# Softmax denominators by four sums of four chunks, one pair of each added by an accumulating DMA

## The chip, the core and the metric

The kernel runs on one core of one Trainium2 chip. The time is that of one execution on the device, in microseconds (us); lower is better. Its engines are TensorE (PE; its weight loads are PEld), VectorE (DVE), ScalarE (ACT), GpSimd (POOL) and SyncE (SP, which issues the DMAs of the kernel before).

## The reference

One transformer block on x of 1 x 2048 x 512, in float32: multi-query attention with 16 query heads of 32, one key and one value head, rotary positions, then a linear layer, each between layer norms and with a residual.

```python
qkv = x @ w_attn.T                      # q: 16 heads of 32, k and v: one head of 32
q = q * cos + _rotate(q) * sin
k = k * cos + _rotate(k) * sin
scores = jnp.einsum('bhqd,bkd->bhqk', q, k) * HEAD_DIM ** (-0.5)
attn = jax.nn.softmax(scores, axis=-1)
out = jnp.einsum('bhqk,bkd->bhqd', attn, v)
...
x = x + _layernorm(attn_ref(_layernorm(x)) )
x = x + _layernorm(_layernorm(x) @ (weight * scale_weight[:, None]).T + bias)
```

## The kernel before

The first stage (tiles of 128 rows) normalizes x, makes q, k and v, rotates and transposes them. The last stage, after the attention, does the output projection, the norms and the linear layer, tile by tile.

Between them lies the attention. The work is cut into 16 groups (`g`), each of 512 queries of four heads, and each group into 16 steps (`c`), one for every chunk of 128 keys. A step on TensorE, in the order of the code at L920 to L939: score products for heads 0 and 1 (`scores`, L888, into one of two banks `s_ps`), a weighted sum of an earlier chunk (`weighted_sum`, L897: four heads, eight matmul records), now and then a total (`total`, L908), score products for heads 2 and 3, then the step's max units (`fill_slot`, `max_unit`, L816: four matmuls each, into one of two rooms `mx_ps`). ScalarE takes each score bank, applies the exponential (L578) and writes 128 x 512 of `probs`, a ring of eight slots of 128 x 2048, one slot for each chunk. Group 15 uses three wider rooms for its scores and one exponential for two heads (L572); it has no max units.

The max units are for the next group: 32 per group, each 1024 scores wide, reduced by VectorE (L663) into `max_part`. A table (`SLOTS`, from `PACE` and `FIRST_PACE`) says how many units each step has; `PACE` is `[2, 2, 2, 0, 2, 2, 2, 3, 2, 3, 2, 2, 2, 2, 2, 2]`, and the first eleven steps of group 0 have three (the last two). At step 10 VectorE forms the negated maximum, at step 12 it is transposed on TensorE (`turn_max`), split by VectorE, and SP puts it into the query operand (`fill_max`, then `fill` for a later group).

The denominators: POOL adds the chunks of `probs` in six sums (`add_chunks`, L324 and L329), of three, three, three, three, two and two chunks, each into one of two buffers `chunk_sum`. That is ten adds of 128 x 2048 per group. TensorE multiplies each finished sum by ones into `den_ps` (`total`), six times per group, the last two in steps 0 and 2 of the next group, the others in steps 7, 9, 12 and 15. VectorE inverts `den_ps` in one instruction (`invert`, L715, step 2), multiplies it by the weighted sums (`scale_att`, step 3), ScalarE rounds the result and VectorE takes the rest (`split_att`, step 5); `att_ready` then lets the next group's first total into `den_ps`. In group 15 POOL makes sums 0, 2 and 4 and VectorE sums 1, 3 and 5.

What orders the work: semaphores between engines, and program order on each. `room_free` (L552) holds ScalarE's first write of a slot until the weighted sum and the chunk sum of the chunk eight before have been done. `total` waits for its sum (`wait_sums`). `fill_slot` waits until the room, used two units before, has been reduced. SP waits for a late sum of group 15 (L400) before the loads of the last stage.

Of the kernel before, what the change touches and what calls it, by code (L numbers as in the profile page):

```python
# [31 lines left out]
QB = 512  # L32
# [18 lines left out]

SUM_ENDS = [2, 5, 8, 11, 13, 15]
SUMS = len(SUM_ENDS)
SUM_STARTS = [0] + [end + 1 for end in SUM_ENDS[:-1]]
TRIPLES = sum(end - start == 2 for start, end in zip(SUM_STARTS, SUM_ENDS))
assert SUM_ENDS[-1] == KC - 1 and SUMS % 2 == 0

# [3 lines left out]
PV_NEW = {3: [0, 1], **{c: [c - 2] for c in range(4, KC)}}  # L61
TOTAL_OLD = {0: [4], 2: [5]}
TOTAL_NEW = {7: [0], 9: [1], 12: [2], 15: [3]}
PACE = [2, 2, 2, 0, 2, 2, 2, 3, 2, 3, 2, 2, 2, 2, 2, 2]
FIRST_PACE = [3, 3, 3, 3, 3, 3, 3, 3, 3, 3, 2]
MAX_END = 10
TURN_STEP = 12
TAKE_STEP = 2
SCALE_STEP = 3
SPLIT_STEP = 5  # L70
assert sum(PACE) == UNITS and sum(FIRST_PACE) == UNITS and len(FIRST_PACE) == MAX_END + 1

# [30 lines left out]
def build(nc, x, w_qkv_t, w_out_t, w_ffn_t, ffn_scale, ffn_bias, cos, sin, eye, out):  # L103
# [3 lines left out]
    with ExitStack() as ctx:  # L107
# [6 lines left out]
        def sem(name):  # L114
            return ctx.enter_context(nc.semaphore(name))
# [113 lines left out]
        pv_done = sem("pv_done")  # L229
        two_summed = sem("two_summed")  # L230
        chunks_summed = sem("chunks_summed")
        last_two_summed = sem("last_two_summed")
        last_summed = sem("last_summed")
# [52 lines left out]

        def sum_of(c):

            return next(i for i, end in enumerate(SUM_ENDS) if c <= end)

        def unit_at(g, k):
# [16 lines left out]

        def wait_sums(eng, g, i):

            if g == NG - 1:
                wait(eng, chunks_summed, g * SUMS + i // 2 + 1)
                wait(eng, last_summed, (i + 1) // 2)
            else:
                wait(eng, chunks_summed, g * SUMS + i + 1)

        def add_chunks(eng, on, g, i, two, whole, triples):

            start, end = SUM_STARTS[i], SUM_ENDS[i]
            at = chunk_sum[:, i % 2, :]  # L320
            ring = [(g * KC + c) % PRING for c in range(start, end + 1)]
            eng.wait_ge(exp_done, HG * (g * KC + start + 2))
            wait(eng, den_done, g * SUMS + i - 1)
            first = on.tensor_tensor(at, probs[:, ring[0], :], probs[:, ring[1], :], ALU.add)  # L324
            if len(ring) == 3:
                first.then_inc(two, 1)
                eng.wait_ge(two, triples + 1)
                eng.wait_ge(exp_done, HG * (g * KC + end + 1))
                on.tensor_tensor(at, at, probs[:, ring[2], :], ALU.add).then_inc(whole, 1)  # L329
            else:  # L330
                first.then_inc(whole, 1)

# [12 lines left out]
        def _(sp):  # L345
# [52 lines left out]

            sp.wait_ge(pv_done, NG * KC - TAIL)
            wait_sums(sp, NG - 1, sum_of(KC - TAIL - 1))  # L400
            sp.dma_start(bias_b[:], ffn_bias.partition_broadcast(P)).then_inc(bias_loaded, 16)

# [22 lines left out]
        def _(pool):  # L425
# [29 lines left out]
            pool.wait_ge(q_turned, TILES)  # L455
            for g in range(NG):
                triples = 0
                for i in range(0, SUMS, 2 if g == NG - 1 else 1):
                    add_chunks(pool, nc.gpsimd, g, i, two_summed, chunks_summed, g * TRIPLES + triples)
                    triples += SUM_ENDS[i] - SUM_STARTS[i] == 2  # L460

# [21 lines left out]
        def _(act):  # L483
# [131 lines left out]
        def _(dve):  # L615
# [96 lines left out]

            def invert(g):
                dve.wait_ge(den_done, (g + 1) * SUMS)
                nc.vector.reciprocal(den_ps[:], den_ps[:]).then_inc(den_inv, 1)  # L715

            def scale_att(g):
                dve.wait_ge(den_inv, g + 1)
                dve.wait_ge(o_taken, g + 1)
                nc.vector.tensor_tensor(den_ps[:], den_ps[:], o_sb[:], ALU.mult).then_inc(att_whole, 1)  # L720
# [68 lines left out]
        def _(pe):  # L789
# [221 lines left out]
```

## Time and profile before

| | us |
|---|---|
| median of 3 runs (1179.42 to 1181.01) | 1180.42 |
| the profiled execution | 1181.31 |
| its span, first to last instruction | 1179.5 |
| TensorE busy in the span | 1096.3 |
| VectorE, ScalarE, POOL busy | 842.5, 677.0, 788.8 |

The granted clock of TensorE was full but for two slices around 100 to 150 us, where it was at half. Matmuls are pipelined, so a busy TensorE need not be at its peak; starts of consecutive instructions tell more than durations. The releaser in brackets is what ended an idle time. The issue of a DMA isn't counted as busy.

### The profile page before, as it was taken

What the parts mean: (1) busy time and instruction counts of PE and PEld (TensorE: products, weight loads), DVE (VectorE), ACT (ScalarE), POOL (GpSimd) and SP (SyncE); (2) the same over time, 40 slices, a digit from 0 to 9 for tenths busy, and PEclk for the clock granted to TensorE, in tenths of its full rate; (3) what the DMA queues carried; (4) which work ended last, traced back from release to release, by engine and by line L of the source; (5) the groups of instructions that cost most, each with busy time, mean ns of one, the idle gap of its engine ahead of it and who ended that gap; (6) DMA issues with size and microseconds to landing.
All of it is one profiled execution on the core that took longest, in us unless ns stands there. A gap on an engine that the chain in (4) does not pass through costs nothing.

```text
span 1179.5 us, 15863 instructions
## 1 busy us (share of the span) xinstructions
PE 1096.3 (93%) x5856; PEld 581.7 (49%) x5856; DVE 842.5 (71%) x1002; ACT 677.0 (57%) x1241; POOL 788.8 (67%) x231
## 2 busy tenths in 40 slices
PE   6999689999999999999999999999999999898996
PEld 5984334444444444444444444444444444236884
DVE  6989566767676767677777677777777777237775
ACT  5540345656565656565656656565656565684664
POOL 2351356878787868696969686868787878761443
PEclk9995599999999999999999999999999999999999
DMA  4250000000000000000010101010101000016541
GB/s 141 74 151 1 1 1 13 16 13 16 17 12 19 10 17 12 23 6 23 6 27 1 27 3 28 1 28 1 28 1 28 1 1 1 1 38 183 165 140 53
DMA packets 36469, 39.15 MB, mean 33 GB/s; under 512 B 5040, under 2 KB 22064, under 8 KB 36400
## 3 DMA queue, kind: packets, MB, share of 16 engines
q1 hardware_dynamic: 36400, 38.23, 11.2%
q8 instruction: 43, 0.70, 0.3%
q14 instruction: 26, 0.21, 0.1%
HBM read 12.78 MB, written 4.19 MB: 14 GB/s over the span
## 4 chain that ended last, share of the span: by engine, by line
PE 83%; DVE 9%; issue 4%; ACT 2%; POOL 1%; DMA 1%; SPq 0%; POOLq 0%; DVEq 0%; ACTq 0%
PE s_ps L888 25%; PE o_ps L897 21%; PE mx_ps L816 18%; PE mx_ps L803 8%; PE den_ps L908 7%; DVE max_part L663 4%; DVE max_part L642 3%; ACT probs L578 1%; PE mx_ps L888 1%; PE s_ps L793 1%; POOL o_t L476 1%; PE o_ps L793 1%; DMA x_in<-x 1%; DVE neg_hi L658 0%; DVE neg_lo L660 0%
## 5 line engine op out<-in xcount | busy, mean ns | idle before, releaser
L578 ACT ACTIVATE probs<-s_ps 128x512 f32<-128x512 f32 x960 | 521.0, 594 | 357.5 <-PE s_ps L888 355.7
L663 DVE TENSOR_REDUCE max_part<-mx_ps 128x1 f32<-128x1024 f32 x480 | 562.6, 1216 | 228.4 <-PE mx_ps L816 227.9
L324 POOL TENSOR_TENSOR chunk_sum<-probs 128x2048 f32<-128x2048 f32 x93 | 426.5, 4586 | 250.9 <-ACT probs L578 236.9
L888 PE MATMUL s_ps<-q_op,k_op 98*128 98x512 f32 x980 | 352.8, 439 | 13.6 <-ACT probs L578 10.2
L816 PE MATMUL mx_ps<-k_op,q_op 96*128 96x512 f32 x1004 | 300.1, 415 | 36.3 <-DVE max_part L663 31.4
L888 PEld LDWEIGHTS s_ps<-q_op,k_op 98*128 98x128 f32 x980 | 166.7, 189 | 283.2 <-ACT probs L578 259.1
L329 POOL TENSOR_TENSOR chunk_sum<-chunk_sum,probs 128x2048 f32<-128x2048 f32 x62 | 283.3, 4570 | 6.9 <-ACT probs L578 1.2
L897 PE MATMUL o_ps<-probs,v_sb 128*32 128x512 f32 x2048 | 271.2, 607 | 0.8 <-ACT o_sb L544 0.7
L816 PEld LDWEIGHTS mx_ps<-k_op,q_op 96*128 96x128 f32 x1004 | 188.6, 195 | 110.1 <-DVE max_part L663 48.6
L908 PE MATMUL den_ps<-chunk_sum,ones 128*32 128x512 f32 x768 | 100.3, 594 | 0.5 <-DVE chunk_sum L324 0.5
L897 PEld LDWEIGHTS o_ps<-probs,v_sb 128*32 128x32 f32 x2048 | 42.1, 108 | 78.7 <-issue 75.5
L715 DVE RECIPROCAL den_ps<-den_ps 128x512 f32<-128x512 f32 x16 | 53.7, 3356 | 17.3 <-PE den_ps L908 17.3
L438 POOL TENSOR_TENSOR q_rot<-rot_a,rot_b 128x512 f32<-128x512 f32 x16 | 20.7, 1294 | 55.7 <-DVE rot_b L704 55.7
L908 PEld LDWEIGHTS den_ps<-chunk_sum,ones 128*32 128x32 f32 x768 | 23.3, 110 | 53.1 <-issue 52.5
L803 PE MATMUL mx_ps<-wout_hi,att_t 128*128 128x512 f32 x128 | 45.0, 414 | 3.2 <-ACT yn L498 3.2
L471 POOL TENSOR_TENSOR x<-xe_in,yn 128x512 f32<-128x512 f32 x16 | 20.7, 1291 | 40.2 <-ACT yn L498 40.2
L476 POOL TENSOR_TENSOR o_t<-x,zn 128x512 f32<-128x512 f32 x16 | 20.5, 1280 | 34.0 <-ACT zn L498 34.0
L803 PE MATMUL mx_ps<-wqkv_hi,xT_hi 128*128 128x288 f32 x128 | 39.8, 311 | 0.3 <-DVE wqkv_lo L619 0.3
L493 ACT ACTIVATE sd<-mv,eps 128x1 f32<-128x1 f32 x64 | 18.8, 293 | 35.6 <-DVE mv L624 35.0
L803 PE MATMUL mx_ps<-wqkv_hi,xT_lo 128*128 128x288 f32 x128 | 38.3, 299 | 0.0
L803 PE MATMUL mx_ps<-wqkv_lo,xT_hi 128*128 128x288 f32 x128 | 38.3, 299 | 0.0
L803 PEld LDWEIGHTS mx_ps<-wout_hi,att_t 128*128 128x128 f32 x128 | 24.9, 194 | 9.9 <-issue 4.4
(78 smaller groups left out, 738.3 us busy)
## 6 DMA issues: line engine op xcount, KB each, us to landing
q_op<-q_hi SPq DMA_DIRECT2D x128, 64.0 KB, 2.0
x_in<-x SPq DMA_DIRECT2D x16, 256.0 KB, 2.7
q_op<-q_lo SPq DMA_DIRECT2D x64, 64.0 KB, 2.0
att_t<-q_hi SPq DMA_DIRECT2D x16, 256.0 KB, 3.3
att_t<-q_lo SPq DMA_DIRECT2D x16, 256.0 KB, 3.5
xe_in<-x SPq DMA_DIRECT2D x16, 256.0 KB, 2.9
out<-o_t SPq DMA_DIRECT2D x16, 256.0 KB, 2.4
wqkv<-w_qkv_t SPq DMA_DIRECT2D x4, 288.0 KB, 5.3
```

What stands on the lines that cost most here:

```text
L324: first = on.tensor_tensor(at, probs[:, ring[0], :], probs[:, ring[1], :], ALU.add)
L329: on.tensor_tensor(at, at, probs[:, ring[2], :], ALU.add).then_inc(whole, 1)
L476: nc.gpsimd.tensor_tensor(o_t[:, u, :], x1[:, u, :], zn[:, u % 2, :], ALU.add).then_inc(o_ready, 1)
L578: nc.scalar.activation(probs[:, n % PRING, i * QB:(i + 1) * QB], s_ps[:, i % 2, :], ACT.Exp, scale=SCALE).then_inc(exp_done, 1)
L642: nc.vector.tensor_reduce(part_of(0, k), first_room(k), AX.X, ALU.max).then_inc(slot_emptied, 1)
L663: nc.vector.tensor_reduce(part_of(g, k), slot_room(n), AX.X, ALU.max).then_inc(slot_emptied, 1)
L715: nc.vector.reciprocal(den_ps[:], den_ps[:]).then_inc(den_inv, 1)
L803: last = nc.tensor.matmul(dst, lhs(a, k), rhs(b, k), start=(k == 0 and n == 0), stop=(k == KE - 1 and n == 2))
L816: mm = nc.tensor.matmul(room[:, half * QB:(half + 1) * QB], q_op[0:QROWS, g % QBUFS, h, u * P:(u + 1) * P], k_op[0:QROWS, (2 * keys + half ...
L888: nc.tensor.matmul(dst, k_op[:, c * P:(c + 1) * P], q_op[:, b, h, :], start=True, stop=True).then_inc(qk_done, 1)
L897: last = nc.tensor.matmul(o_ps[h * D:(h + 1) * D, :], v_sb[:, c, :], probs[:, (g * KC + c) % PRING, h * QB:(h + 1) * QB], start=(c == 0), ...
L908: last = nc.tensor.matmul(den_ps[h * D:(h + 1) * D, :], ones[:], chunk_sum[:, i % 2, h * QB:(h + 1) * QB], start=(i == 0), stop=(i == SUMS ...
```

## The change

The 16 chunks of a group are summed in four sets of four. Of each set, the second chunk is added onto the first, in place in `probs`, by a DMA that POOL issues (`sum_pair`); POOL adds the third and fourth into `chunk_sum` and then adds the DMA's result (`sum_set`). So there are four totals, in steps 9 and 12 and in steps 2 and 3 of the next group. In group 15 there is no such DMA: POOL makes sets 0 and 2, VectorE sets 1 and 3, with three adds each (`sum_last`). Every step has two max units; in steps with three slots, one is filled ahead of the second pair of scores. The reciprocal comes in four pieces, in steps 3 to 6; scale moves to step 7 and split to step 8.

```diff
-SUM_ENDS = [2, 5, 8, 11, 13, 15]
-SUMS = len(SUM_ENDS)
...
+SET = 4
+SUMS = KC // SET
...
-TOTAL_OLD = {0: [4], 2: [5]}
-TOTAL_NEW = {7: [0], 9: [1], 12: [2], 15: [3]}
-PACE = [2, 2, 2, 0, 2, 2, 2, 3, 2, 3, 2, 2, 2, 2, 2, 2]
+TOTAL_OLD = {2: [2], 3: [3]}
+TOTAL_NEW = {9: [0], 12: [1]}
+PACE = [2] * KC
...
-SCALE_STEP = 3
-SPLIT_STEP = 5
+INVERT_STEPS = [3, 4, 5, 6]
+SCALE_STEP = 7
+SPLIT_STEP = 8
+PIECES = len(INVERT_STEPS)
+PIECE = QB // PIECES
+LATE_SLOTS = 2
...
+        def sum_last(eng, on, i, part, parts, whole):
+            g, at = NG - 1, chunk_sum[:, i % 2, :]
+            eng.wait_ge(den_done, g * SUMS + i - 1)
+            eng.wait_ge(exp_done, HG * (g * KC + SET * i + 2))
+            on.tensor_tensor(at, probs[:, ring(g, SET * i), :], probs[:, ring(g, SET * i + 1), :],
+                             ALU.add).then_inc(part, 1)
...
+            on.tensor_tensor(at, at, probs[:, ring(g, SET * i + 3), :], ALU.add).then_inc(whole, 1)
...
             sp.wait_ge(pv_done, NG * KC - TAIL)
-            wait_sums(sp, NG - 1, sum_of(KC - TAIL - 1))
+            wait_set(sp, NG - 1, (KC - TAIL - 1) // SET)
...
+            def sum_pair(g, i):
+                pool.wait_ge(pv_done, g * KC + SET * i + 1)
+                pool.wait_ge(exp_done, HG * (g * KC + SET * i + 2))
+                nc.gpsimd.dma_start(probs[:, ring(g, SET * i), :], probs[:, ring(g, SET * i + 1), :],
+                                    accum_op=ALU.add).then_inc(pair_summed[i], 16)
+
+            def sum_set(g, i):
+                at = chunk_sum[:, i % 2, :]
+                pool.wait_ge(exp_done, HG * (g * KC + SET * i + 4))
+                wait(pool, den_done, g * SUMS + i - 1)
+                nc.gpsimd.tensor_tensor(at, probs[:, ring(g, SET * i + 2), :], probs[:, ring(g, SET * i + 3), :],
+                                        ALU.add).then_inc(half_summed, 1)
+                pool.wait_ge(half_summed, g * SUMS + i + 1)
+                pool.wait_ge(pair_summed[i], 16 * (g + 1))
+                nc.gpsimd.tensor_tensor(at, at, probs[:, ring(g, SET * i), :], ALU.add).then_inc(set_summed, 1)
+
+            for g in range(NG - 1):
+                for i in range(SUMS):
+                    sum_pair(g, i)
+                    sum_set(g, i)
+            for i in range(0, SUMS, 2):
+                sum_last(pool, nc.gpsimd, i, half_summed, (NG - 1) * SUMS + i, set_summed)
...
-                    wait_sums(act, g, sum_of(c))
+                    if g == NG - 1 or c % SET == 0:
+                        wait_set(act, g, c // SET)
+                    elif c % SET == 1:
+                        act.wait_ge(pair_summed[c // SET], 16 * (g + 1))
+                    else:
+                        act.wait_ge(half_summed, g * SUMS + c // SET + 1)
...
-            def invert(g):
+            def invert(g, i):
+                part = den_ps[:, i * PIECE:(i + 1) * PIECE]
                 dve.wait_ge(den_done, (g + 1) * SUMS)
-                nc.vector.reciprocal(den_ps[:], den_ps[:]).then_inc(den_inv, 1)
+                nc.vector.reciprocal(part, part).then_inc(den_inv, 1)
...
+                    if g > 0 and c in INVERT_STEPS:
+                        invert(g - 1, INVERT_STEPS.index(c))
+                    if g > 0 and c == SCALE_STEP:
+                        scale_att(g - 1)
                     if g > 0 and c == SPLIT_STEP:
                         split_att(g - 1)
                     for i, (to, k) in enumerate(SLOTS[g, c]):
                         reduce_slot(n + i, to, k)
...
+                    if g == NG - 1 and c % (2 * SET) == 2 * SET - 1:
+                        i = c // SET
+                        sum_last(dve, nc.vector, i, last_part_summed, i - 1, last_summed)
...
+                    slots = [(FIRST_SLOT[g, c] + i, to, k) for i, (to, k) in enumerate(SLOTS[g, c])]
+                    late = len(slots) - LATE_SLOTS
                     scores(g, c, 0)
                     scores(g, c, 1)
+                    for n, to, k in slots[:late] if late > 0 else []:
+                        if k is not None:
+                            fill_slot(n, to, k)
...
+                    for n, to, k in slots[:late] if late > 0 else []:
+                        if k is None:
+                            fill_slot(n, to, k)
                     scores(g, c, 2)
                     scores(g, c, 3)
-                    for i, (to, k) in enumerate(SLOTS[g, c]):
-                        fill_slot(FIRST_SLOT[g, c] + i, to, k)
+                    for n, to, k in slots[late:] if late > 0 else slots:
+                        fill_slot(n, to, k)
```

## Rows read from the trace of the kernel before

**Rows 1.** The page, the chain that ended last: shares of the span by line.
```profile
PE s_ps L888 25%; PE o_ps L897 21%; PE mx_ps L816 18%; PE mx_ps L803 8%; PE den_ps L908 7%; DVE max_part L663 4%; DVE max_part L642 3%; ACT probs L578 1%; PE mx_ps L888 1%; PE s_ps L793 1%; POOL o_t L476 1%; PE o_ps L793 1%; DMA x_in<-x 1%; DVE neg_hi L658 0%; DVE neg_lo L660 0%
```

**Rows 2.** Windows: group 0, groups 1 to 13, 14, 15; busy us, clock, DMA.
```profile
core 0: us, PE busy (x) PEld busy (x) DVE busy (x) ACT busy (x) POOL busy (x), PEclk, DMA share, GB/s
125.57:202.78 77.21, 67.41 (x293) 33.55 (x294) 47.83 (x44) 35.89 (x65) 41.10 (x9) 0.84 0.00 1
202.78:961.85 759.07, 727.90 (x3966) 346.41 (x3965) 554.40 (x495) 464.11 (x859) 595.45 (x130) 1.00 0.06 15
961.85:1020.10 58.25, 53.34 (x287) 22.95 (x286) 33.19 (x30) 35.98 (x67) 45.81 (x11) 1.00 0.00 1
1020.10:1065.65 45.55, 43.73 (x273) 15.42 (x273) 19.16 (x9) 34.16 (x36) 27.42 (x6) 1.00 0.18 53
```

**Rows 3.** Timeline of TensorE, plain step and one with a total: start, length, what.
```profile
604.49 0.68 PE L888 MATMUL s_ps<-q_op,k_op 98*128 98x512 f32 x2
...
607.59 0.68 PE L888 MATMUL s_ps<-q_op,k_op 98*128 98x512 f32 x2
608.20 1.07 PE L897 MATMUL o_ps<-probs,v_sb 128*32 128x512 f32 x8
609.08 1.04 PE L908 MATMUL den_ps<-chunk_sum,ones 128*32 128x512 f32 x8
...
611.54 0.68 PE L888 MATMUL s_ps<-q_op,k_op 98*128 98x512 f32 x2
```

**Rows 4.** The same view, starts of steps 3, 5, 7 and 8 of a group.
```profile
563.31 0.68 PE L888 MATMUL s_ps<-q_op,k_op 98*128 98x512 f32 x2
...
570.38 0.68 PE L888 MATMUL s_ps<-q_op,k_op 98*128 98x512 f32 x2
...
576.56 0.70 PE L888 MATMUL s_ps<-q_op,k_op 98*128 98x512 f32 x2
...
581.56 0.73 PE L816 MATMUL mx_ps<-k_op,q_op 96*128 96x512 f32 x2 [0.86 <-DVE max_part L663]
582.13 0.63 PE L888 MATMUL s_ps<-q_op,k_op 98*128 98x512 f32 x2
```

**Rows 5.** Timeline of POOL in the same group.
```profile
560.41 4.60 POOL L324 TENSOR_TENSOR chunk_sum<-probs 128x2048 f32<-128x2048 f32 x1 [2.48 <-ACT probs L578]
565.09 4.57 POOL L329 TENSOR_TENSOR chunk_sum<-chunk_sum,probs 128x2048 f32<-128x2048 f32 x1
```

**Rows 6.** Timeline of VectorE: the reciprocal, and two max reductions.
```profile
562.21 3.36 DVE L715 RECIPROCAL den_ps<-den_ps 128x512 f32<-128x512 f32 x1
...
607.33 2.36 DVE L663 TENSOR_REDUCE max_part<-mx_ps 128x1 f32<-128x1024 f32 x2 [0.75 <-PE mx_ps L816]
```

**Rows 7.** Groups of instructions by line: a reciprocal of one column.
```profile
L629 DVE RECIPROCAL rs<-sd 128x1 f32<-128x1 f32 x64 | 9.7, 152 | 7.5 <-ACT sd L493 6.5
```

**Rows 8.** DMA issues: KB each, median us from issue to landing.
```profile
att_t<-q_hi SPq DMA_DIRECT2D x16, 256.0 KB, 3.3
...
wout<-w_out_t SPq DMA_DIRECT2D x1, 1024.0 KB, 6.0
...
q_op<-neg_hi SPq DMA_DIRECT2D x16, 8.0 KB, 1.8
```

**Rows 9.** Windows (columns as in rows 2), where the last stage's loads begin.
```profile
1063.00:1070.00 7.00, 6.51 (x39) 3.85 (x32) 6.98 (x3) 0.60 (x1) 0.00 (x0) 1.00 0.92 271
```

**Rows 10.** Timeline of all engines in group 15.
```profile
1041.56 1.94 ACT L572 ACTIVATE probs<-mx_ps 128x1024 f32<-128x1024 f32 x2 [1.05 <-PE mx_ps L888]
...
1047.32 4.58 POOL L329 TENSOR_TENSOR chunk_sum<-chunk_sum,probs 128x2048 f32<-128x2048 f32 x1
...
1049.87 4.19 DVE L324 TENSOR_TENSOR chunk_sum<-probs 128x2048 f32<-128x2048 f32 x1 [7.86 <-ACT probs L572]
...
1054.09 2.29 DVE L329 TENSOR_TENSOR chunk_sum<-chunk_sum,probs 128x2048 f32<-128x2048 f32 x1
...
1064.65 1.07 PE L908 MATMUL den_ps<-chunk_sum,ones 128*32 128x512 f32 x8 [0.49 <-DVE chunk_sum L324]
```

**Rows 11.** Timeline of TensorE in group 0: a third unit of a step.
```profile
156.52 0.73 PE L816 MATMUL mx_ps<-k_op,q_op 96*128 96x512 f32 x2 [0.87 <-DVE max_part L663]
```

More of the change, by code:

```diff
@@ L50 @@
 EARLY_UNITS = 2
-SUM_ENDS = [2, 5, 8, 11, 13, 15]
-SUMS = len(SUM_ENDS)
-SUM_STARTS = [0] + [end + 1 for end in SUM_ENDS[:-1]]
-TRIPLES = sum(end - start == 2 for start, end in zip(SUM_STARTS, SUM_ENDS))
-assert SUM_ENDS[-1] == KC - 1 and SUMS % 2 == 0
+SET = 4
+SUMS = KC // SET
 PV_OLD = {0: [14], 1: [15]}
 PV_NEW = {3: [0, 1], **{c: [c - 2] for c in range(4, KC)}}
-TOTAL_OLD = {0: [4], 2: [5]}
-TOTAL_NEW = {7: [0], 9: [1], 12: [2], 15: [3]}
-PACE = [2, 2, 2, 0, 2, 2, 2, 3, 2, 3, 2, 2, 2, 2, 2, 2]
+TOTAL_OLD = {2: [2], 3: [3]}
+TOTAL_NEW = {9: [0], 12: [1]}
+PACE = [2] * KC
 FIRST_PACE = [3, 3, 3, 3, 3, 3, 3, 3, 3, 3, 2]
@@ L229, in build @@
         pv_done = sem("pv_done")
-        two_summed = sem("two_summed")
-        chunks_summed = sem("chunks_summed")
-        last_two_summed = sem("last_two_summed")
+        pair_summed = [sem(f"pair_summed{i}") for i in range(SUMS)]
+        half_summed = sem("half_summed")
+        set_summed = sem("set_summed")
+        last_part_summed = sem("last_part_summed")
         last_summed = sem("last_summed")
@@ L285, in q_part @@
             return (slice(None), bass.ds(t - u, HG), slice(u * P, (u + 1) * P))
-        def sum_of(c):
-            return next(i for i, end in enumerate(SUM_ENDS) if c <= end)
         def unit_at(g, k):
@@ L307, in score_room, with ring, wait_set @@
             return s_ps[:].rearrange("p b n -> p (b n)") if r % 3 == 2 else mx_ps[:, r % 3, :]
[L309 to L313, printed above, removed]
-            else:
[L315 to L331, printed above, removed]
+        def ring(g, c):
+            return (g * KC + c) % PRING
+        def wait_set(eng, g, i):
+            if g < NG - 1:
+                wait(eng, set_summed, g * SUMS + i + 1)
+            elif i % 2 == 0:
+                wait(eng, set_summed, g * SUMS + i // 2 + 1)
+            else:
+                wait(eng, last_summed, i // 2 + 1)
+        def sum_last(eng, on, i, part, parts, whole):
[4 more added lines that the diff above has]
+                             ALU.add).then_inc(part, 1)
+            eng.wait_ge(part, parts + 1)
+            eng.wait_ge(exp_done, HG * (g * KC + SET * i + 3))
+            on.tensor_tensor(at, at, probs[:, ring(g, SET * i + 2), :], ALU.add).then_inc(part, 1)
+            eng.wait_ge(part, parts + 2)
+            eng.wait_ge(exp_done, HG * (g * KC + SET * i + 4))
+            on.tensor_tensor(at, at, probs[:, ring(g, SET * i + 3), :], ALU.add).then_inc(whole, 1)
         def qkv_ps(slot):
@@ L455, in _ @@
             pool.wait_ge(q_turned, TILES)
[L456 to L460, printed above, removed]
+            def sum_pair(g, i):
[18 more added lines that the diff above has]
+                sum_last(pool, nc.gpsimd, i, half_summed, (NG - 1) * SUMS + i, set_summed)
             def slots(j):
@@ L710, in _ @@
             span(dve, 1, 2, NQB + 1, slots_a, start=-1)
-            def invert(g):
+            def invert(g, i):
+                part = den_ps[:, i * PIECE:(i + 1) * PIECE]
                 dve.wait_ge(den_done, (g + 1) * SUMS)
-                nc.vector.reciprocal(den_ps[:], den_ps[:]).then_inc(den_inv, 1)
+                nc.vector.reciprocal(part, part).then_inc(den_inv, 1)
             def scale_att(g):
-                dve.wait_ge(den_inv, g + 1)
+                dve.wait_ge(den_inv, PIECES * (g + 1))
                 dve.wait_ge(o_taken, g + 1)
@@ L734, in _ @@
                     n = FIRST_SLOT[g, c]
-                    if g > 0 and c == TAKE_STEP:
-                        invert(g - 1)
+                    if g > 0 and c in INVERT_STEPS:
+                        invert(g - 1, INVERT_STEPS.index(c))
+                    if g > 0 and c == SCALE_STEP:
+                        scale_att(g - 1)
                     if g > 0 and c == SPLIT_STEP:
@@ L740, in _ @@
                         reduce_slot(n + i, to, k)
-                    if g > 0 and c == SCALE_STEP:
-                        scale_att(g - 1)
                     if c == MAX_END and g + 1 < NG:
                         negate(g + 1, n + len(SLOTS[g, c]))
-                    if g == NG - 1 and c in SUM_ENDS[1::2]:
-                        i = sum_of(c)
-                        add_chunks(dve, nc.vector, g, i, last_two_summed, last_summed, i // 2)
+                    if g == NG - 1 and c % (2 * SET) == 2 * SET - 1:
+                        i = c // SET
+                        sum_last(dve, nc.vector, i, last_part_summed, i - 1, last_summed)
             dve.wait_ge(wffn_split, 1)
@@ L755, in slots @@
                     if isinstance(s, int) and s == LAST_SLOT:
-                        invert(NG - 1)
+                        for i in range(PIECES):
+                            invert(NG - 1, i)
                         scale_att(NG - 1)
@@ L905, in total @@
                     wait(pe, att_ready, 2 * g)
-                wait_sums(pe, g, i)
+                wait_set(pe, g, i)
                 for h in range(HG):
```

## The prediction

> **What bounds the kernel now.** I began with the chain of work that ended last [rows 1]: it runs almost wholly through TensorE, by score products (L888), weighted sums (L897), max products (L816) and totals (L908), so removed TensorE work counts wherever nothing else is late. Then the stages [rows 2]. The steady stretch holds groups 1 to 13: 759.07 us, 58.39 each, TensorE busy 728 us; POOL is busy 595, VectorE 554, ScalarE 464. Around it lie group 0 (77.21, slowed by a granted clock of 0.84), group 14 (58.25) and group 15 (45.55).
>
> Then single steps, from one first score product to the next [rows 3]: 604.49 to 607.59, a plain step (four scores, one weighted sum, two max units), takes 3.10; 607.59 to 611.54, the same with a total, 3.95, so a total costs 0.85. Not all steps are so tight [rows 4]: step 7 (three units and a total) runs from 576.56 to 582.13, 5.57, and its third unit sits 0.86 idle for a max reduction, since there are two rooms; step 9 repeats it. Steps 3 and 4 together take 7.07 (563.31 to 570.38), step 3 having no units.
>
> **The change part by part, in a steady group.**
>
> *Totals.* Six become four: 2 x 0.85 = 1.70 us off TensorE. Nothing covers it; it counts.
>
> *Two units everywhere.* Steps 7 and 9 lose their third unit: without it they would take 3.95, so 5.57 - 3.95 = 1.62 each, 3.24 for both. Their units go to step 3, which becomes a plain step with a second weighted sum (0.88, from 608.20 to 609.08 [rows 3]), 3.98; with a plain step 4 that makes 7.08 against 7.07. The totals keep their price wherever they stand. So far -4.94.
>
> *Reciprocal in four pieces.* One of 3.36 us becomes four of a quarter. They cost together at least 3.36, at most 3.36 + 4 x 0.15, the time of a one-column reciprocal [rows 6, 7], so 0.84 to 0.99 each. Two reductions last 2.36 [rows 6], which leaves 0.74 of a plain step. Step 3 carries a weighted sum and a total more, which hides the first piece; the three in steps 4 to 6 overrun by 0.10 to 0.25 each, 0.3 to 0.75 together. The second room's fill has about 0.3 of slack, so 0 to 0.5 reaches TensorE; I take 0.25. Scale (step 7) and split (step 8) come later, but the next total waits for the split only in step 9. Without that cover they would hold the total and all scores behind it.
>
> *POOL's adds.* Ten of 4.6 us per group [rows 5] become eight, and four accumulating DMAs of 1 MiB are issued between them. POOL has room: 8 x 4.6 = 36.8 of about 53.7. The order is what matters: issue, add of the other two chunks, wait for the DMA, final add, next issue. With D the time from issue to the semaphore, a set cannot repeat faster than D + 4.57 + two gaps of about 0.08 (from 565.01 to 565.09 [rows 5]), some D + 4.75. Four sets fit into 53.7 us if D is at most 13.4 - 4.75 = 8.7. Above that each us costs 4 us per group: queued behind the waiting final add are POOL's next issue and adds, and waiting for these are ScalarE (a probs slot is rewritten eight chunks on) and TensorE's totals, the one in step 3 with only some 2 us to spare by these step times.
>
> *D.* No POOL DMA and no accumulation is in the trace. Rows near it: a plain 1 MiB load lands after 6.0 us, 256 KB from SBUF to SBUF after 3.3, 8 KB after 1.8 [rows 8]; with the DMA engines 92% busy they moved 271 GB/s [rows 9], 294 at full load, 3.6 us per MiB. So D is 1.8 + 3.6 = 5.4 if the second operand and the arithmetic are free, 8.9 if the data pass twice, 12.5 if the two reads and the write come one after another. The descriptors are made by POOL, which may add to any of these. I take about 8: a second read seems unavoidable, and rows of 8 KB should move better than the mixed pieces of that stretch. At 8 nothing is lost; the margin is 0.7 us.
>
> What the Trainium skill says of D stands apart. "DMA: Bandwidth & Descriptors", section "Anatomy of one DMA — SWDGE (gpsimd) path", fits such a transfer as 2.0 us plus bytes over 436 GB/s, and "Collectives: The Full Stack", section "The bandwidth ceiling: the fold count and why AG ≠ RS ≠ AR", says that an add in the DMA engines halves the rate because it reads two sources. Together an estimate of 2.0 + 2 x 2.4 = 6.8, by which the sum would be the same, with more margin. No run here shows either yet.
>
> *Steady sum.* -4.94 + 0.25 = -4.7 per group, to 53.7; groups 1 to 14: 14 x 4.7 = -65.8.
>
> *Group 0.* Three units per step stay, but one is now filled before the scores, where it waits for no reduction. Steps 3 to 9 lose an idle 0.87 each [rows 11] (seven times), 6.1, and two totals go, 1.7. The three half-clock steps before may give 0 to 2 more; I take 1. In all -9.
>
> *Group 15.* POOL and VectorE each make six adds instead of five, three in a row per set. POOL still owes the last set of group 14: two adds after its last exponential, so 9.2 us into the group; then set 0, 13.8 us, to 23. The exponential that overwrites chunk 0 came 22 us into the group (the second of two from 1041.56, so at 1042.5, against 1020.1 [rows 2, 10]) and would come at 20.7 without the two totals: a stall of some 2. Moreover VectorE's add at 1049.87 took 4.19 us, beside one of POOL's that ran to 1051.90; the next took 2.29 with POOL idle [rows 10]: it waited 2 us for POOL's to end. POOL's adds will now be back to back where VectorE's fall, so each meeting can cost either side 2 to 4 us, and there are up to six. Behind VectorE's three adds is the split, for which the total in step 9 waits; and the last total already waits for VectorE [rows 10]. The SP queue's wait before the bias load moves to a later sum, with the first loads of the last stage behind it, but these are needed only after the last total. Ends: 0 and +10; I take +7.
>
> The Trainium skill speaks against the change here: "SBUF — State Buffer", section "Who interferes with whom", says that a VectorE instruction with two SBUF inputs and a GpSimd instruction that reads SBUF shut each other out for a whole instruction. The 4.19 us agree. If they merely shared, group 15 would cost about +2 by the stall above and the total would be 5 us lower.
>
> *Tail.* Four reciprocal pieces before the last stage: 0 to +0.6, taken as +0.4.
>
> **Sum.** -65.8 - 9 + 7 + 0.4 = -67.4. The profiled execution took 1181.31 (span 1179.5), 0.9 above the median 1180.42 of the runs shown: 1181.31 - 67.4 = 1113.9, or 1113 against the median.
>
> **Rivals.**
> - *The DMA holds POOL up, a loss.* The place is the final add of each set, the price 4 us per group for each us of D above 8.7. The whole gain is gone when each of 14 groups loses 4.8, at D = 9.9. With D = 11 the loop takes 63 us per group, 130 more than forecast: 1243; with D = 12.5, 1327. For it: two passes give 8.9 already, on the wrong side of 8.7. Against it: the bounds start at 5.4, and POOL has 1.5 steps of idle time for the issue itself.
> - *The gain is half eaten.* Either D is between 8.7 and 9.9 (at 9.3, 56.2 per group, +35: 1148), or the pieces and the moved split hold the max units so that the 3.24 us of steps 7 and 9 don't come (1113 + 14 x 3.2 = 1158). For it: steps 4 to 6 have VectorE at 3.20 to 3.35 of 3.10 us. Against it: step 9, with a total, makes up 0.85.
> - *No net effect*: D just at 9.9, 1180.
>
> **How the numbers follow.** Forecast 0.56 (own range 1097 to 1128: the bounds of the pieces, 14 x -0.25 to +0.25, of group 15, -7 to +3, of group 0 and of my reading of steps), half eaten 0.21, no effect 0.02, loss 0.21. About 0.2% (2.4 us) is what a measurement of this kernel can tell from no change. Faster 0.77, same 0.02, slower 0.21. The range for 8 in 10 takes in the forecast and the half-eaten cases and leaves out the loss: 1096 to 1178.
>
> **What would show it.** D: the time to landing of the new transfers, 5.4 to 8.7. Steps: plain ones still 3.10; 7 without idle before its units, 3.10; 9 at 3.95; a group 53.4 to 54. POOL: its final adds start straight after the half adds; waiting before them for the DMA means the loop binds. ScalarE: waits for POOL in steps 8 and 12 would show the same. Four pieces of 0.84 to 0.99; idle TensorE before L816 in steps 6 and 7 of up to 0.5. Group 15: VectorE adds of over 2.3 us beside POOL's, and 46 to 55 us in all. I'd be wrong if D passed 8.7, or if the plain step were set by something that a denser stream slows.

## The result, and the profile after

| | before | after |
|---|---|---|
| median, us (range of the runs) | 1180.39 (1179.42 to 1181.01) | 1106.12 (1105.89 to 1106.36) |
| span of the profiled execution | 1179.5 | 1104.1 |
| TensorE, VectorE, POOL busy | 1096.3, 842.5, 788.8 | 1049.5, 855.3, 708.3 |

The ratio is 0.9372, with a 95% interval of 0.9355 to 0.9388: 74 us faster, where 67 were forecast (1113). Windows by stage, as in [rows 2] (TensorE, its weight loads, VectorE, ScalarE and POOL busy, granted clock, DMA share, GB/s): group 0, groups 1 to 13, group 14, group 15, and all that follows the first output product, here called the tail.

```profile
125.95:189.04 63.09, 59.61 (x277) 30.86 (x278) 47.75 (x44) 35.88 (x65) 31.02 (x10) 0.93 0.29 59
189.04:878.56 689.52, 689.52 (x3758) 341.94 (x3757) 558.16 (x534) 464.19 (x859) 519.83 (x156) 1.00 0.46 95
878.56:931.86 53.30, 50.59 (x270) 22.49 (x269) 33.30 (x33) 35.87 (x67) 39.98 (x13) 1.00 0.41 83
931.86:988.18 56.32, 44.82 (x256) 15.36 (x256) 27.91 (x13) 34.29 (x36) 38.47 (x8) 0.94 0.16 43
988.18:1104.10 115.92, 98.78 (x452) 79.23 (x448) 82.53 (x231) 60.44 (x114) 41.11 (x32) 0.96 0.41 130
```

Against [rows 2], group 0 went from 77.21 to 63.09 (-14.1), groups 1 to 13 from 58.39 to 53.04 each (13 x -5.35 = -69.6), group 14 lost 4.95, group 15 grew from 45.55 to 56.32 (+10.8), the tail from 113.85 to 115.92 (+2.1), and the start by 0.4: -75.4 of span. In the steady stretch TensorE is now busy in all of the 689.52 us: no wait of TensorE for another engine shows there.

The first score products of steps 5 and 9 of a steady group, on TensorE (start, duration, engine, line, operation):

```profile
524.46 0.68 PE L918 MATMUL s_ps<-q_op,k_op 98*128 98x512 f32 x2
...
536.86 0.68 PE L918 MATMUL s_ps<-q_op,k_op 98*128 98x512 f32 x2
```

Four steps in 12.40 us: 3.10 each, as a plain step [rows 3], with step 7 among them, which took 5.57 before [rows 4]. VectorE beside them:

```profile
523.37 0.96 DVE L744 RECIPROCAL den_ps<-den_ps 128x128 f32<-128x128 f32 x1
524.23 2.32 DVE L691 TENSOR_REDUCE max_part<-mx_ps 128x1 f32<-128x1024 f32 x2
526.47 0.96 DVE L744 RECIPROCAL den_ps<-den_ps 128x128 f32<-128x128 f32 x1
```

A piece and two reductions fill 3.10 us exactly (523.37 to 526.47): an instruction starts some 0.1 us before the end recorded for the one ahead, so 0.96 + 2.32 fits, where the prediction added 0.84 to 0.99 and 2.36. POOL in the same group, against [rows 5]:

```profile
518.55 0.87 POOL L464 DMA_DIRECT2D probs<-probs  x1 [1.84 <-PE o_ps L927]
521.57 4.58 POOL L472 TENSOR_TENSOR chunk_sum<-probs 128x2048 f32<-128x2048 f32 x1 [2.15 <-ACT probs L606]
526.23 4.60 POOL L476 TENSOR_TENSOR chunk_sum<-chunk_sum,probs 128x2048 f32<-128x2048 f32 x1
530.78 0.84 POOL L464 DMA_DIRECT2D probs<-probs  x1
```

The final add (L476) starts right behind the half add (L472), and the next issue right behind that; POOL waits for weighted sums and exponentials. The landing of the new DMAs (us from the issue, shortest, median and longest), their queue (packets, MB, share of the DMA engines' time) and the waits (total, times, longest) say why:

```profile
DMA to landing us min/median/max: 6.9/7.2/9.1
```

```profile
q0 software_dynamic: 8640, 62.92, 28.3%
```

```profile
POOL chunk_sum L476 <- DMA probs<-probs: 5.0, 8, 1.5
...
PE mx_ps L846 <- DVE max_part L691: 2.7, 8, 0.4
```

The new transfers land 7.2 us after their issue in the median, and up to 9.1; 8 of the 60 final adds wait for them, 5.0 us in all, and no total of groups 0 to 14 waits for POOL. TensorE's max products wait for reductions 2.7 us in the whole run, all of it in group 0.

In group 15 POOL and VectorE make the sums together. Timeline of four engines there (the bracket is the idle time before, and what ended it):

```profile
949.37 3.02 DVE L327 TENSOR_TENSOR chunk_sum<-probs 128x2048 f32<-128x2048 f32 x1 [1.94 <-ACT probs L600]
...
950.32 6.49 POOL L334 TENSOR_TENSOR chunk_sum<-chunk_sum,probs 128x2048 f32<-128x2048 f32 x1
...
952.42 6.54 DVE L331 TENSOR_TENSOR chunk_sum<-chunk_sum,probs 128x2048 f32<-128x2048 f32 x1
...
956.98 1.02 ACT L600 ACTIVATE probs<-mx_ps 128x1024 f32<-128x1024 f32 x1 [3.47 <-POOL chunk_sum L334]
...
961.95 1.94 PE L938 MATMUL den_ps<-chunk_sum,ones 128*32 128x512 f32 x8 [5.98 <-DVE q_lo L647]
...
967.57 1.20 PE L918 MATMUL mx_ps<-q_op,k_op 98*128 98x512 f32 x4
...
987.06 1.19 PE L938 MATMUL den_ps<-chunk_sum,ones 128*32 128x512 f32 x8 [4.19 <-DVE chunk_sum L334]
```

Adds of 4.6 (POOL) and 2.3 us (VectorE) become up to 6.5 where they meet, and they seem to take turns: POOL's ends at 956.81 (950.32 + 6.49), VectorE's 2.15 later (952.42 + 6.54). ScalarE then waits 3.47 for POOL's sum, TensorE 5.98 for the split behind VectorE's adds and 4.19 for its last sum. Behind the 5.98 the granted clock falls as well (window, columns as in [rows 2]): it is 0.66 over these ten us, where the whole of group 15 had 1.00 before [rows 2].

```profile
960.00:970.00 10.00, 8.05 (x33) 2.69 (x34) 1.89 (x2) 3.88 (x5) 3.70 (x1) 0.66 0.00 0
```

### The profile page after: what moved, and what is told of

The parts are those of the page before. It is cut to its first block, busy times and chain, and to the rows that moved or that the text cites. A ratio compares the mean times of both kernels' runs of the same rounds, so it can differ in the third digit from the quotient of the medians.

```text
span 1104.1 us, 15458 instructions
## 1 busy us (share of the span) xinstructions
PE 1049.5 (95%) x5600; PEld 574.5 (52%) x5600; DVE 855.3 (77%) x1051; ACT 677.0 (61%) x1241; POOL 708.3 (64%) x262
## 3 DMA queue, kind: packets, MB, share of 16 engines
HBM read 12.78 MB, written 4.19 MB: 15 GB/s over the span
## 4 chain that ended last, share of the span: by engine, by line
PE 84%; DVE 6%; issue 5%; POOL 2%; ACT 1%; DMA 1%; SPq 0%; POOLq 0%; ACTq 0%; DVEq 0%
PE s_ps L918 25%; PE o_ps L927 22%; PE mx_ps L846 20%; PE mx_ps L833 9%; PE den_ps L938 5%; DVE max_part L670 3%; DVE max_part L691 1%; PE s_ps L823 1%; POOL o_t L499 1%; DVE chunk_sum L331 1%; PE o_ps L823 1%; PE mx_ps L918 1%; DMA x_in<-x 1%; POOL chunk_sum L331 0%; POOL chunk_sum L334 0%
## 5 line engine op out<-in xcount | busy, mean ns | idle before, releaser
L472 POOL TENSOR_TENSOR chunk_sum<-probs 128x2048 f32<-128x2048 f32 x60 | 274.6, 4577 | 161.2 <-ACT probs L606 161.2
L918 PE MATMUL s_ps<-q_op,k_op 98*128 98x512 f32 x980 | 348.0, 436 | 5.9 <-DMA q_op<-neg_lo 3.2
L846 PE MATMUL mx_ps<-k_op,q_op 96*128 96x512 f32 x1004 | 289.7, 409 | 3.5 <-DVE max_part L691 2.7
L476 POOL TENSOR_TENSOR chunk_sum<-chunk_sum,probs 128x2048 f32<-128x2048 f32 x60 | 275.4, 4591 | 9.1 <-DMA probs<-probs 5.0
L464 POOL DMA_DIRECT2D probs<-probs x60 | 52.2, 871 | 75.9 <-PE o_ps L927 75.9
L744 DVE RECIPROCAL den_ps<-den_ps 128x128 f32<-128x128 f32 x64 | 60.5, 953 | 40.0 <-PE den_ps L938 40.0
L938 PE MATMUL den_ps<-chunk_sum,ones 128*32 128x512 f32 x512 | 68.0, 603 | 10.2 <-DVE q_lo L647 6.0
L938 PEld LDWEIGHTS den_ps<-chunk_sum,ones 128*32 128x32 f32 x512 | 14.9, 110 | 43.8 <-issue 31.9
```

The lines of the kernel that those rows point to most:

```text
L464: nc.gpsimd.dma_start(probs[:, ring(g, SET * i), :], probs[:, ring(g, SET * i + 1), :], accum_op=ALU.add).then_inc(pair_summed[i], 16)
L472: nc.gpsimd.tensor_tensor(at, probs[:, ring(g, SET * i + 2), :], probs[:, ring(g, SET * i + 3), :], ALU.add).then_inc(half_summed, 1)
L476: nc.gpsimd.tensor_tensor(at, at, probs[:, ring(g, SET * i), :], ALU.add).then_inc(set_summed, 1)
L744: nc.vector.reciprocal(part, part).then_inc(den_inv, 1)
L846: mm = nc.tensor.matmul(room[:, half * QB:(half + 1) * QB], q_op[0:QROWS, g % QBUFS, h, u * P:(u + 1) * P], k_op[0:QROWS, (2 * keys + half ...
L918: nc.tensor.matmul(dst, k_op[:, c * P:(c + 1) * P], q_op[:, b, h, :], start=True, stop=True).then_inc(qk_done, 1)
```

## The experiments

Two theories stood against each other in most of them. Mine: the gain comes from TensorE's own work (totals, third units), the DMA is hidden as long as it lands within about 8.7 us, and group 15 gives part back because POOL and VectorE shut each other out. The rivals: the DMA itself is a cost or needs no hiding; another part of the edit brought the gain; group 15 is slower for another reason. The period of a steady group is taken from one turn of the maxima (L831 before, L861 after) to the next; it is 58.39 before and 53.03 after.

**POOL adds the pair in place of the DMA.**

```diff
-nc.gpsimd.dma_start(probs[:, ring(g, SET * i), :], probs[:, ring(g, SET * i + 1), :],
-                    accum_op=ALU.add).then_inc(pair_summed[i], 16)
+first = probs[:, ring(g, SET * i), :]
+nc.gpsimd.tensor_tensor(first, first, probs[:, ring(g, SET * i + 1), :],
+                        ALU.add).then_inc(pair_summed[i], 1)
...
```

> The pair of each set is added by POOL itself, in place, instead of by the DMA; all else as in the changed kernel. Theory (POOL's loop binds when it is longer than the steps): three adds of 4.6 us and three gaps, 14.0 per set, 56.0 per group, against 53.04 of TensorE's steps: about 3 us more in each of 15 groups, 1145 to 1152, with POOL busy without a gap and TensorE waiting for POOL in the total of step 3. Rival (POOL's idle quarter would have been enough, the DMA brings nothing): 1106.

Measured: 1132.09 us, ratio 0.9585 (0.957 to 0.960). POOL, in the timeline of a steady group, and the waits:

```profile
598.67 4.61 POOL L465 TENSOR_TENSOR probs<-probs 128x2048 f32<-128x2048 f32 x1
603.23 4.61 POOL L473 TENSOR_TENSOR chunk_sum<-probs 128x2048 f32<-128x2048 f32 x1
607.91 4.59 POOL L477 TENSOR_TENSOR chunk_sum<-chunk_sum,probs 128x2048 f32<-128x2048 f32 x1
612.47 4.59 POOL L465 TENSOR_TENSOR probs<-probs 128x2048 f32<-128x2048 f32 x1
```

```profile
PE den_ps L939 <- POOL chunk_sum L477: 21.7, 14, 2.6
```

POOL runs without a gap, a set takes 13.8 us (598.67 to 612.47), a group 54.98, and one total per group waits for it, 21.7 us in 14 times. POOL's chain sets the pace, as the theory says; I had put it 13 to 20 us dearer, since I counted gaps between adds, which start 4.56 to 4.68 apart with none between. So the DMA is worth 26 of the 74 us, by taking a quarter of the adds off POOL.

**The DMA issued late,** behind the half add of its own set.

```diff
                 pool.wait_ge(half_summed, g * SUMS + i + 1)
+                sum_pair(g, i)
                 pool.wait_ge(pair_summed[i], 16 * (g + 1))
...
                 for i in range(SUMS):
-                    sum_pair(g, i)
                     sum_set(g, i)
```

> The accumulating DMA is issued after the add of the third and fourth chunk, no longer before it, so that the two follow each other instead of overlapping. Theory (a set cannot repeat faster than the work that follows one another on POOL and the DMA): 4.6 + 7.2 + 4.6 and some gaps, 16.7 per set, 67 per group, 1290 to 1315. Rival (there is slack enough for a late pair, nothing waits): 1106 to 1115.

Measured: 1356.34 us (one run). POOL's timeline and the waits:

```profile
603.38 0.88 POOL L464 DMA_DIRECT2D probs<-probs  x1 [0.30 <-POOL chunk_sum L472]
610.41 4.56 POOL L477 TENSOR_TENSOR chunk_sum<-chunk_sum,probs 128x2048 f32<-128x2048 f32 x1 [6.15 <-DMA probs<-probs]
...
619.78 0.88 POOL L464 DMA_DIRECT2D probs<-probs  x1 [0.30 <-POOL chunk_sum L472]
```

```profile
POOL chunk_sum L477 <- DMA probs<-probs: 384.6, 60, 8.4
...
ACT probs L606 <- POOL chunk_sum L477: 137.5, 43, 6.0
PE den_ps L938 <- POOL chunk_sum L477: 62.2, 25, 5.7
```

With the issue, the landing and the final add in a row, a set takes 16.4 us (603.38 to 619.78). All 60 final adds wait for the DMA, and ScalarE and TensorE wait for POOL, as the rival "the DMA holds POOL up" had it for a slow DMA. A group takes 68.3 to 73.1 us, more than four such sets (65.6): ScalarE and POOL wait for each other in turn (at 634.25 a half add starts 2.94 us late for an exponential), and TensorE's granted clock is 0.886 over the run, against 0.971 in the changed kernel. The two shares were not separated. Where the issue stands in POOL's order decides between a gain of 74 us and a loss of 176.

**A plain copy in place of the adding DMA.** It leaves the first chunk of each pair out of the denominators.

```diff
-nc.gpsimd.dma_start(probs[:, ring(g, SET * i), :], probs[:, ring(g, SET * i + 1), :],
-                    accum_op=ALU.add).then_inc(pair_summed[i], 16)
+nc.gpsimd.dma_start(probs[:, ring(g, SET * i), :], probs[:, ring(g, SET * i + 1), :]
+                    ).then_inc(pair_summed[i], 16)
```

> The DMA copies the second chunk over the first instead of adding it, which leaves the first chunk out of every denominator. Theory (the second read is what takes the accumulation beyond a copy): landing falls from 7.2 to 4.5 to 6 us, and the time stays at 1106, since the transfer was hidden. Rival (the arithmetic and the second read are free, the making of descriptors on POOL sets the landing): 7.2 as before, 1106.

Measured: 1106.15 us (one run), the same as the changed kernel. Its DMA issues (KB each, median us to landing) and queues:

```profile
probs<-probs POOLq DMA_DIRECT2D x60, 1024.0 KB, 4.6
```

```profile
q0 software_dynamic: 8640, 62.92, 14.6%
```

The addition costs 2.6 us of landing, and the share of the DMA engines' time doubles: 0.146 x 1104 / 60 = 2.7 us for one MiB as a copy, 0.283 x 1104 / 60 = 5.2 as an addition. None of it reaches the time; it is hidden. "Collectives: The Full Stack" of the Trainium skill, section "The bandwidth ceiling: the fold count and why AG ≠ RS ≠ AR", has a ReduceScatter at half the rate of an AllGather because its add reads two sources. The doubling here, 2.7 to 5.2, agrees.

**All slots behind the scores, and then the old table of units too.** First every max unit is put back behind the second pair of scores:

```diff
-LATE_SLOTS = 2
+LATE_SLOTS = 4
```

> All max units and the turn are filled behind the second pair of scores again, as in the kernel before. Theory (step 12 and group 0 gained beyond the forecast by the earlier slot): the idle before the third unit in group 0 returns, 0.9 us in steps 3 to 9, and its half-clock stretch lasts until some 149 us instead of 135; step 12 takes 0.3 to 0.4 more in each of 14 groups: 10 to 14 from group 0 and 5 from step 12, 1121 to 1125. Rival (the clock and step 12 gained by something else): 1112, the seven idles alone.

Then, with that, steps 7 and 9 get their third unit back and step 3 none:

```diff
-PACE = [2] * KC
+PACE = [2, 2, 2, 0, 2, 2, 2, 3, 2, 3, 2, 2, 2, 2, 2, 2]
-LATE_SLOTS = 2
+LATE_SLOTS = 4
```

> The old table of max units (none in step 3, three in 7 and 9), and all slots behind the scores as in the run before this one; four totals, DMA and pieces stay. Theory (the third units cost 1.62 us each in steps 7 and 9): 3.2 us per group over the run before this one, 14 x 3.2 = 45, 1166 to 1170. Rival (two totals less are what counts): within 10 us of the run before this one.

Measured: 1124.71 us (ratio 0.9523, 0.9507 to 0.9539) and 1168.28 (0.9892, 0.9875 to 0.9909); a steady group takes 53.56 and 56.66. So of 5.36 us per group, 58.39 - 56.66 = 1.73 belong to the totals (with the DMA and the pieces at no cost), 56.66 - 53.56 = 3.10 to the table of units, and 53.56 - 53.03 = 0.53 to the earlier turn in step 12, the only step of a steady group with three slots. Most of the first kernel's loss lies elsewhere, in group 0: from its first turn to the next it takes 67.2 us, against 55.8 in the changed kernel. The windows of its first steps, with late slots and then in the changed kernel:

```profile
130.00:135.00 5.00, 4.28 (x10) 2.42 (x8) 3.58 (x3) 1.78 (x4) 0.00 (x0) 0.50 0.00 0
135.00:140.00 5.00, 4.54 (x10) 2.66 (x10) 2.92 (x3) 1.39 (x4) 0.00 (x0) 0.50 0.00 0
140.00:150.00 10.00, 9.28 (x32) 4.49 (x32) 4.24 (x4) 3.72 (x8) 1.01 (x1) 0.59 0.00 0
```

```profile
130.00:135.00 5.00, 5.00 (x14) 3.48 (x13) 3.58 (x4) 2.84 (x6) 0.00 (x0) 0.55 0.00 0
135.00:140.00 5.00, 4.34 (x15) 2.42 (x15) 5.00 (x5) 2.67 (x6) 0.00 (x0) 1.00 0.00 0
```

With late slots the granted clock stays at 0.50, the lower of its two levels (1.2 of 2.4 GHz), to 140 us and averages 0.59 in the ten after. With an early one TensorE is busy in all of 130 to 135 (5.00 against 4.28), and the clock is full from 135 us to the end of group 0.

The 11.4 us are not all clock. Steps 0 to 3, from the group's first score product to that of step 4, take 25.85 us with late slots (from 126.10) and 17.74 with an early one (from 125.95): 8.1. In steps 4 to 9 the early unit still waits for a reduction, 0.33 to 0.35 where the third unit waited 0.86 behind the scores, and a step takes 4.16 (152.02 to 156.18) in place of 4.63: 2.8 in six steps. Step 12 gives the other 0.5. The first score product of step 4 in TensorE's timeline, before, with late slots and in the changed kernel:

```profile
152.47 0.62 PE L888 MATMUL s_ps<-q_op,k_op 98*128 98x512 f32 x2
```

```profile
151.95 0.63 PE L918 MATMUL s_ps<-q_op,k_op 98*128 98x512 f32 x2
```

```profile
143.69 0.67 PE L918 MATMUL s_ps<-q_op,k_op 98*128 98x512 f32 x2
...
153.05 0.73 PE L846 MATMUL mx_ps<-k_op,q_op 96*128 96x512 f32 x2 [0.33 <-DVE max_part L691]
```

How much of the 8.1 is the clock, and how much the gaps that the early unit fills at half clock, was not separated.

**The reciprocal in one piece,** in step 3.

```diff
-INVERT_STEPS = [3, 4, 5, 6]
+INVERT_STEPS = [3]
```

> The reciprocal in one piece in step 3. Theory (whole, it holds the reductions of step 3 back by some 2.4 us, of which 1 is covered): TensorE idles 1 to 2 us before the max units of step 4 in each of 15 groups, 1120 to 1136. Rival (step 3, with a weighted sum and a total more, covers it whole): 1106.

Measured: 1131.85 us (ratio 0.9583, 0.9567 to 0.9599), 54.73 per group, 1.70 more. The waits:

```profile
PE mx_ps L846 <- DVE max_part L691: 19.2, 36, 0.8
```

One instruction of 3.37 us (the mean of 16) makes the reductions late and the max products wait 19.2 us, against 2.7 with pieces. The pieces do not save VectorE work (60.5 us of reciprocals in all, against 53.8); they keep the table of two units free of waits.

**Group 15: VectorE makes all four sums.**

```diff
...
-            for i in range(0, SUMS, 2):
-                sum_last(pool, nc.gpsimd, i, half_summed, (NG - 1) * SUMS + i, set_summed)
...
+                    if g == NG - 1 and c == INVERT_STEPS[0]:
+                        sum_last(dve, nc.vector, 0, last_part_summed, 0, last_summed)
...
-                    if g == NG - 1 and c % (2 * SET) == 2 * SET - 1:
-                        i = c // SET
-                        sum_last(dve, nc.vector, i, last_part_summed, i - 1, last_summed)
+                    if g == NG - 1 and c in (SPLIT_STEP, 11, 15):
+                        i = {SPLIT_STEP: 1, 11: 2, 15: 3}[c]
+                        sum_last(dve, nc.vector, i, last_part_summed, 2 * i, last_summed)
```

> In group 15 VectorE makes all four sums, POOL none; set 0 ahead of the reciprocal pieces, set 1 behind the split. Theory (what group 15 lost is VectorE's and POOL's adds shutting each other out, and the total of step 9 waiting for a split that stands behind VectorE's adds): adds back to 2.3 us but one beside POOL's last, group 15 from 56.3 to 44 to 46, the stage after it 1 to 2 us shorter, 1092 to 1096. Rival (three adds in a row are the cost, wherever they run): with twelve in a row on one engine no gain, 1106 or more.

Measured: 1095.83 us (1095.41 to 1097.01), ratio 0.9282 (0.9269 to 0.9295), 10.3 below the changed kernel. It beats both kernels. The timeline of group 15:

```profile
937.07 4.56 POOL L474 TENSOR_TENSOR chunk_sum<-chunk_sum,probs 128x2048 f32<-128x2048 f32 x1
...
939.68 4.10 DVE L325 TENSOR_TENSOR chunk_sum<-probs 128x2048 f32<-128x2048 f32 x1 [16.82 <-ACT probs L596]
...
956.37 1.04 PE L936 MATMUL den_ps<-chunk_sum,ones 128*32 128x512 f32 x8
...
959.46 1.21 PE L916 MATMUL mx_ps<-q_op,k_op 98*128 98x512 f32 x4
...
976.83 1.19 PE L936 MATMUL den_ps<-chunk_sum,ones 128*32 128x512 f32 x8 [2.04 <-DVE chunk_sum L332]
```

VectorE's twelve adds take 2.28 to 2.29 us each but one: 4.10, beside POOL's last, which ends at 941.63. From the last turn to the first output product it takes 56.0 us, against 66.8 in the changed kernel and 56.9 before. The gain is all in that stretch; the tail stays at 115.95. TensorE's waits fall from 5.98 to none and from 4.19 to 2.04, and its granted clock is 1.00 in the whole group: from the total of step 9 to the third score products behind it, the same instructions take 3.09 (956.37 to 959.46), where the changed kernel took 5.62 (961.95 to 967.57). Waits and clock, 5.98 + 2.15 + 2.5, are 10.6 of the 10.8 us. The edit also moves the second set behind the split, so the total of step 9 no longer stands behind VectorE's adds; what that order is worth alone was not measured.

**The same, with POOL busy beside it.** POOL makes six adds of no use, on a buffer that nobody needs any more.

```diff
+            for k in range(6):
+                wait(pool, spare_done, k)
+                nc.gpsimd.tensor_tensor(idle, was, was, ALU.add).then_inc(spare_done, 1)
...
             dve.wait_ge(wffn_split, 1)
+            dve.wait_ge(spare_done, 6)
```

> As the run in which VectorE makes all sums of group 15, but POOL makes six adds of 96 x 2048 beside it, on memory that nobody uses then and that have no use. Theory (shut out for whole instructions): VectorE's adds beside them take 4 to 7 us instead of 2.3, group 15 is 5 to 10 us longer than without them, 1098 to 1104. Rival (they share, or only dependences between them counted): adds of 2.3 to 3, the same time as without them.

Measured: 1108.21 us (ratio 0.9379, 0.9362 to 0.9395), 12.4 above the same kernel with POOL idle, so dearer than the 5 to 10 expected: TensorE waits 7.65 us for VectorE's second sum, and in the window from 970 to 975 us the granted clock is 0.50. Its timeline in group 15:

```profile
944.77 31.10 POOL L486 TENSOR_TENSOR q_op<-q_op 96x2048 fp32r<-96x2048 f32 x6 [2.93 <-PE mx_ps L924]
...
946.34 5.57 DVE L333 TENSOR_TENSOR chunk_sum<-chunk_sum,probs 128x2048 f32<-128x2048 f32 x1
...
978.05 2.29 DVE L330 TENSOR_TENSOR chunk_sum<-chunk_sum,probs 128x2048 f32<-128x2048 f32 x1
```

While POOL adds, the same VectorE instruction takes 5.57; as soon as POOL is done (975.87), 2.29. Its own work does not change and POOL's buffer is another, so POOL's adding alone costs VectorE 3.3 us in such a meeting. "SBUF — State Buffer" of the Trainium skill, section "Who interferes with whom", says that a VectorE instruction with two SBUF inputs contends with a GpSimd instruction that reads SBUF, and calls their shared ports an exclusive lock. The 4.10 and 5.57 us in place of 2.29 agree.

**One DMA only.** After these runs the tail's 2.1 us were unexplained. In the kernel in which POOL adds every pair, one pair of group 0 is given back to a DMA:

```diff
+                if (g, i) == (0, 0):
+                    nc.gpsimd.dma_start(first, probs[:, ring(g, SET * i + 1), :],
+                                        accum_op=ALU.add).then_inc(one_summed, 16)
+                else:
...
```

> As the kernel in which POOL adds every pair, but the first pair of group 0 is added by one accumulating DMA that POOL issues. What is asked is where 2.7 us at the very end come from: from the end of POOL's last add to the end of the span it is 2.5 us in the kernel before and 2.6 where POOL adds every pair, but 5.2 to 5.3 in all kernels with 60 DMAs issued by POOL. Theory: it is a fixed cost of a program in which POOL issues any DMA. Then one DMA brings all of it: 5.2 to 5.3 us there, and 1132.1 + 2.7, less up to 0.5 for the add that POOL no longer makes, 1134.3 to 1134.8. Rival: it grows with the number of these DMAs, 0.05 us each: 2.6 to 2.7 us there, and 1131.6 to 1132.2.

Measured: 1132.23 us, the same as without that DMA (1132.09), and 2.5 us from the end of POOL's last add to the end of the span. The theory of a fixed cost fell. What differs is POOL's closing instruction, the drain, which starts at that last add. The trace's view of the line under which it is recorded gives engine, operation, count, shortest/median/longest in ns and start; first before, then with 60 DMAs (after) and with one; with none (POOL adds every pair) it takes 1364 ns:

```profile
L107 POOLq DRAIN  x1: 1369/1369/1369, 1175.7 to 1175.7; - x1
```

```profile
L110 POOLq DRAIN  x1: 6292/6292/6292, 1097.6 to 1097.6; - x1
```

```profile
L110 POOLq DRAIN  x1: 1465/1465/1465, 1125.5 to 1125.5; - x1
```

The drain grows from 1.37 to 6.29 us with 60 DMAs, 82 ns for each, and by 0.10 with one. With plain copies it takes 6.29 too. The last transfer of the output hides a short one; with 60 the end moves by 2.8 us (from the end of POOL's last add to the end of the span, 2.48 before and 5.25 after). That the growth is even between 1 and 60 was not tried.

## Why the prediction was right or wrong, point by point

- **Sum: -67.4 forecast, -75.4 of span measured; 1113 against 1106.12, within its own range of 1097 to 1128.** Groups 1 to 14 gave 8.7 us more than forecast (74.5 against 65.8) and group 0 gave 5.1 more; group 15 took 3.8 more back and the tail 1.7. The misses have opposite signs, so a part of the closeness is luck.
- **Totals.** Right: 1.70 per group forecast, 1.73 measured, which holds all that the DMA and the pieces cost besides.
- **Two units everywhere.** Right in mechanism, and near in size: 3.24 forecast, 3.10 measured. Steps 7 and 9 lost their waits, as [rows 4] let one expect.
- **The reciprocal's pieces: +0.25 forecast, none measured.** They take 0.95 to 0.97 each, as bounded, but the overrun of steps 4 to 6 was reckoned from durations added end to end; by starts the three instructions fit into 3.10.
- **Step 12: a term left out.** The early slot was costed in group 0 only; in every steady group it gives 0.53 through the turn. With the pieces' 0.25 this is why a group takes 53.04 and not 53.4 to 54, and why the fourteen groups are the largest miss.
- **D and POOL's order.** The mechanism was right: D's median of 7.2 lies between the bounds of 5.4 and 8.9, under the limit of 8.7 and the 8 that I took. The longest transfer took 9.1, and the 8 final adds that waited show that the margin is small; single late ones did not reach TensorE. Two passes, as the 8.9 assumed; but a pass takes 2.7 us of engine time and not the 3.6 that I read off a stretch of mixed, smaller pieces [rows 9]. The late issue shows that POOL's chain sets the pace once the DMA stands in it, and POOL's own adds show what the DMA is worth; that 8.7 is the exact limit was not measured.
- **Group 0: -9 forecast, -14.1 measured.** Two terms failed, with opposite signs. "Steps 3 to 9 lose an idle 0.87 each" was too much: some 0.33 of it stayed, and steps 4 to 9 gave 2.8 us by the early slot. "The three half-clock steps before may give 0 to 2 more; I take 1" was far too little: steps 0 to 3 went from 26.9 us (125.57 to 152.47) to 17.7, which is 9.2, where the forecast had 1.9 with step 3's idle. The full clock came some 14 us earlier than with late slots. That the sum missed by only 5 is partly luck.
- **Group 15: +7 forecast, bounds 0 and +10, +10.8 measured.** The mechanism was right as far as it went: adds that shut each other out, the split behind VectorE's adds holding the total of step 9, and ScalarE's stall at chunk 8, 3.47 where I had some 2. With VectorE alone the whole of it goes. The term mis-sized is "each meeting can cost either side 2 to 4 us": the adds at 950.32 and 952.42 grew by 1.9 and 4.3, so both sides pay, one after the other, and TensorE waits 5.98 for the split and 4.19 for the last sum, where it waited 0.49 before [rows 10]. The term left out is TensorE's clock, which fell behind the first of these waits and cost 2.5. Less the two totals, 1.7, these make 5.98 + 3.70 + 2.5 - 1.7 = 10.5.
- **Tail: +0.4 forecast, bounds 0 and 0.6, +2.1 measured: wrong.** The step costed the four reciprocals, which take 3.39 together against 3.36, and missed POOL's drain, +2.8. The work between the first output product and POOL's last add takes 110.67 us against 111.37; why it is 0.7 shorter was not pursued.
- **Rivals.** The loss needed D above 9.9: the late issue made its waits appear, but the changed kernel has only a few and short ones. Of "half eaten", D passed 8.7 in single transfers and not in the median, and reductions hold the max units of steady groups only with the reciprocal in one piece, for 26 us.

## What to carry to other kernels

An accumulating DMA is nearly a free adder (here 0.87 us of POOL for each issue, and 2.8 us at the program's end) if it is issued one step ahead, so that its 7 us lie beside other work of the queue that will wait for it; the same DMA issued where its result is needed is a heavy loss. Before work is shared between POOL and VectorE, see in the timeline whether their instructions grow where they meet: here one engine alone was 10 us faster than both. A wait of TensorE can cost more than its length, if its granted clock falls after it. When a step fits by a tenth of a microsecond, add starts, not durations.

## What the runs showed of the hardware that was not expected

- Adding in a DMA doubles the DMA engines' time (2.7 to 5.2 us per MiB) and lengthens the landing from 4.6 to 7.2 us; its issue holds POOL 0.87 us.
- POOL's drain at the program's end is 82 ns longer for each DMA that POOL has issued, 4.9 us for 60, of which 2.8 show in the time.
- VectorE's and POOL's adds of 2.29 and 4.6 us take up to 6.5 when they meet, on both sides.
- With one max unit filled earlier in each step, TensorE's granted clock in group 0 was full some 14 us sooner than with late slots; the first four steps took 17.7 us in place of 25.9.
- After TensorE had stood idle for 5.98 us in group 15, its granted clock was 0.66 over ten us, and the same products took 5.62 us in place of 3.09.
